# Experts to last attention: moving guest work between the last three iterations

### What does this kernel compute?

```python
xn = layernorm(x)
# s: the last attention ("Full")
q, k, v = (rope(heads(xn @ W.T + b)) for W, b in ((Wq, bq), (Wk, bk), (Wv, bv)))
probs = softmax(q @ k.T / sqrt(8), axis=-1)
s = unrope(probs @ v) @ Wo.T + bo
# f: the experts ("Experts")
z = rms_norm(xn, gamma_x)
logits = einsum('bsd,etd->bset', z, rms_norm(slot_embeds, gamma_slot))
slots = einsum('bsd,bset->betd', z, softmax(logits, axis=1))
done = gelu(slots @ w1) @ w2
f = einsum('bnd,bsn->bsd', done, softmax(logits over all slots))
x = x + s * silu(f)
```

### What was edited?

The guests of the last attention are placed anew. The first batch's heads, parts and values move from iteration 14 to 13 (the values' rotation from 15 to 14); in iteration 15 stand 28 maxima of the first batch instead of 10, spread over eleven places, and the heads of the second batch, which stood among the maxima behind the experts. The synchronizing engine writes the second batch's parts before it waits for the experts' end, and reads the stacks behind that; the constants' rows and the late weights come after the stack reads. New places for guests are cut into the experts' iteration.

```diff
 (Experts.tensor: guests 0 to 12 instead of 0 to 5)
+            guest(b, 2)
             if ahead:
                 look(b + 1, "B", 2)
             if here:
                 across(b, "A", 0)
+            guest(b, 3)
...
-            guest(b, 5)
+            guest(b, 11)
...
+            guest(b, 12)
 (Full)
-    FIRST = 10
+    FIRST = 28
...
+    def sp_out(self, sp, b, s):
+        if b < NB:
+            k = b % 3
+            sp.wait_ge(self.rested, 2 * b + s + 1)
+            sp.wait_ge(self.qk_back[k], self.qk_base[k] + 48 * (b // 3))
+            for n in range(3):
+                to = self.QKD[k, s, :, n] if s == 0 else self.QKD[k, s, n]
+                sp.e.dma_start(to.rearrange("a p t -> p a t"), self.part[:, :, :]).then_inc(self.qk_out[s], 16)
+
+    def sp_back(self, sp, b, s):
+        if b < NB:
+            k, back = b % 3, self.qk_back[b % 3]
+            sp.wait_ge(self.qk_out[s], 48 * (b + 1))
+            sp.wait_ge(self.weighed, 64 * (b - 2))
+            dst = (self.QS, self.KS)[s][k]
+            sp.e.dma_start(dst[0:72, :, :].rearrange("p h t -> p (h t)"), ...).then_inc(back, 16)
...
     (early_sync)
+            if b == 13:
+                self.sp_parts(sp, 0, 0)
             if b == 14:
-                self.sp_parts(sp, 0, 0)
+                self.sp_parts(sp, 0, 1)
             if b == 15:
-                self.sp_parts(sp, 0, 1)
+                self.sp_out(sp, 1, 0)
...
     def sync(self, sp):
+        self.sp_out(sp, 1, 1)
         self.experts.over(sp)
+        self.sp_back(sp, 1, 0)
+        self.sp_back(sp, 1, 1)
+        self.sp_constants(sp, 1)
+        self.sp_constants(sp, 2)
         for dst, src in ((self.WO[:, :], self.late_ins[0]), (self.BO[:, :], self.late_ins[1])):
             sp.e.dma_start(dst, src).then_inc(self.rest_in, 16)
-        self.sp_constants(sp, 1)
-        self.sp_constants(sp, 2)
...
-        other_parts(1, 0)
-        other_parts(1, 1)
...
     (early_gpsimd)
-            if b == 14:
+            if b == 13:
                 self.g_heads(g, 0, place)
                 self.g_first(g, 0, place)
                 self.g_others(g, 0, place)
+            if (b, place) == (14, 0):
+                self.g_values(g, 0)
             if (b, place) == (15, 0):
-                self.g_values(g, 0)
+                self.g_heads(g, 1, 0)
+                self.g_first(g, 1, 0)
+                self.g_others(g, 1, 0)
...
     def early_tensor(self, pe, experts):
+        heads = {0: 0, 1: 1, 6: 2, 8: 3}
+        maxima = {1: (0, 4), 2: (4, 6), 3: (6, 8), 4: (8, 10), 5: (10, 12), 6: (12, 14), 7: (14, 16), 8: (16, 18),
+                  9: (18, 20), 10: (20, 22), 11: (22, 28)}
+        following = {1: 0, 3: 1, 9: 2, 11: 3}
...
+            if b == 13 and place in heads:
+                n = heads[place]
                 pe.wait_ge(self.w, 32 + 96)
                 pe.wait_ge(experts.xt, NB)
-                pe.wait_ge(experts.putx, NB)
-                pe.wait_ge(self.rotated, place)
-                self.pe_heads(pe, 0, place // 2, place % 2, 0)
-            if (b, place) == (14, 5):
+                pe.wait_ge(experts.putx, NB - 1)
+                pe.wait_ge(self.rotated, n)
+                self.pe_heads(pe, 0, n // 2, n % 2, 0)
...
-            if b == 15 and place >= 4:
                 pe.wait_ge(self.vb_put, 1)
+            if b == 15 and place in maxima:
+                pe.wait_ge(experts.putx, NB)
                 pe.wait_ge(experts.exp, 8 * NB)
-                for u in range(4) if place == 4 else range(4, self.FIRST):
+                for u in range(*maxima[place]):
                     self.pe_maximum(pe, 0, u)
+            if b == 15 and place in following:
+                n = following[place]
+                pe.wait_ge(self.rotated, 4 + n)
+                self.pe_heads(pe, 1, n // 2, n % 2, 3)
...
     (early_scalar)
+            if (b, place) == (15, 4):
+                self.a_first(a, 1, 0)
+            if (b, place) == (15, 5):
+                self.a_others(a, 1, 0)
...
     (early_vector)
+        heads = {0: 0, 1: 1, 5: 2, 6: 3}
+        maxima = {1: (0, 4), 2: (4, 6), 3: (6, 10), 4: (10, 14), 5: (14, 16), 6: (16, 22), 7: (22, 28)}
+        following = {1: 0, 3: 1, 6: 2, 7: 3}
...
     (tensor and vector)
         for u in range(self.FIRST, 64):
-            if u == 12:
-                heads(1, 0, 0)
-            if u == 16:
-                heads(1, 0, 1)
-            if u == 28:
-                heads(1, 1, 0)
-            if u == 32:
-                heads(1, 1, 1)
             if u == 36:
                 fold(0, 0)
             maximum(0, u)
```

More of the change, by code:

```diff
@@ L1185, in tensor @@
                 up(b, 0)
+                guest(b, 4)
                 across(b, "A", 1)
+                guest(b, 5)
                 up(b, 1)
-            guest(b, 2)
+            guest(b, 6)
             if norms:
@@ L1194, in tensor @@
                 across(b, "A", 2)
+            guest(b, 7)
             if ahead:
@@ L1200, in tensor @@
                 look(b + 1, "A", 1)
-            guest(b, 3)
+            guest(b, 8)
             if here:
                 up(b, 2)
+                guest(b, 9)
                 up(b, 3)
-            guest(b, 4)
+            guest(b, 10)
             if here:
@@ L1378, in vector @@
                 look(b + 1, "B", 1)
+            root(self.rs, self.vt, 6, 9)
             guest(b, 1)
-            root(self.rs, self.vt, 6, 9)
             if here:
@@ L1521, in sp_constants @@
         sp.e.dma_start(self.KS[j][72:75, :, :].rearrange("p h t -> p (h t)"), self.ones_in).then_inc(self.ones_put, 16)
-    def sp_parts(self, sp, b, s):
[L1524 to L1538, removed]
+    def sp_out(self, sp, b, s):
[12 more added lines that the diff above has]
+            dst = (self.QS, self.KS)[s][k]
+            sp.e.dma_start(dst[0:72, :, :].rearrange("p h t -> p (h t)"),
+                           self.QKD[k, s].rearrange("m a (i h) t -> (m a i) (h t)", i=8)).then_inc(back, 16)
+            if s == 0:
+                sp.e.dma_start(self.QS[k][72:75, :, :].rearrange("p h t -> p (h t)"), self.none_in).then_inc(back, 16)
+    def sp_parts(self, sp, b, s):
+        self.sp_out(sp, b, s)
+        self.sp_back(sp, b, s)
     def early_sync(self, sp):
@@ L1674, in project @@
             g.e.tensor_tensor(self.X1[:, k], self.G[:, k], self.X1[:, k], ALU.add).then_inc(self.x1_put, 1)
[L1676 to L1679, removed]
+        self.g_heads(g, 1, 1)
+        self.g_first(g, 1, 1)
+        self.g_others(g, 1, 1)
         fold(0, 0)
@@ L1717, in early_tensor @@
     def early_tensor(self, pe, experts):
+        heads = {0: 0, 1: 1, 6: 2, 8: 3}
+        maxima = {1: (0, 4), 2: (4, 6), 3: (6, 8), 4: (8, 10), 5: (10, 12), 6: (12, 14), 7: (14, 16), 8: (16, 18),
+                  9: (18, 20), 10: (20, 22), 11: (22, 28)}
+        following = {1: 0, 3: 1, 9: 2, 11: 3}
         def guest(b, place):
-            if b == 14 and place < 4:
+            if b == 13 and place in heads:
+                n = heads[place]
                 pe.wait_ge(self.w, 32 + 96)
                 pe.wait_ge(experts.xt, NB)
-                pe.wait_ge(experts.putx, NB)
-                pe.wait_ge(self.rotated, place)
-                self.pe_heads(pe, 0, place // 2, place % 2, 0)
-            if (b, place) == (14, 5):
+                pe.wait_ge(experts.putx, NB - 1)
+                pe.wait_ge(self.rotated, n)
+                self.pe_heads(pe, 0, n // 2, n % 2, 0)
+            if (b, place) == (13, 11):
                 pe.wait_ge(self.rotated, 4)
                 self.pe_values(pe, 0, 0)
-            if b == 15 and place >= 4:
+            if (b, place) == (13, 12):
                 pe.wait_ge(self.vb_put, 1)
+            if b == 15 and place in maxima:
+                pe.wait_ge(experts.putx, NB)
                 pe.wait_ge(experts.exp, 8 * NB)
-                for u in range(4) if place == 4 else range(4, self.FIRST):
+                for u in range(*maxima[place]):
                     self.pe_maximum(pe, 0, u)
+            if b == 15 and place in following:
+                n = following[place]
+                pe.wait_ge(self.rotated, 4 + n)
+                self.pe_heads(pe, 1, n // 2, n % 2, 3)
         return guest
@@ L1864, in guest @@
         def guest(b, place):
-            if b == 14 and place % 2 == 0:
+            if b == 13 and place in (0, 2):
                 self.a_first(a, 0, place // 2)
-            if b == 14 and place % 2 == 1:
+            if b == 13 and place in (1, 3):
                 self.a_others(a, 0, place // 2)
+            if (b, place) == (15, 4):
+                self.a_first(a, 1, 0)
+            if (b, place) == (15, 5):
+                self.a_others(a, 1, 0)
         return guest
@@ L1903, in gathered @@
             a.e.copy(self.OE[:, :], ps[:, 7, :]).then_inc(self.oe, 1)
-        for s in range(2):
-            first_part(1, s)
-            other_parts(1, s)
+        first_part(1, 1)
+        other_parts(1, 1)
         fold_out(0, 0)
```

(15 more changed lines are left out.)

### What does the profiler show before the change?

The page is one execution under the profiler, slowest core; times in us unless marked ns, Lnnn a source line. Parts: engine busy times, 40 slices in busy tenths (PEclk is TensorE's granted clock), DMA queues, the critical chain, the costliest instruction groups (busy, mean ns, idle before and its releaser), DMA issues.

```text
span 3018.1 us, 55793 instructions
## 1 busy us (share of the span) xinstructions
PE 2795.6 (93%) x20844; PEld 1517.9 (50%) x20844; DVE 2248.2 (74%) x4504; ACT 1799.1 (60%) x4753; POOL 1478.3 (49%) x1899
## 2 busy tenths in 40 slices
PE   5878999998997999998897999998999999999997
PEld 4745666665443666665443666665233333333332
DVE  6558988984668989985577666654888888888882
ACT  4326776765324767765334666653476767777776
POOL 4039989884228989896221111112244344344332
PEclk9889999999998999999998999999899999999999
DMA  6711111111000111111101111002434334344230
GB/s 156 171 63 26 26 38 26 32 32 26 22 4 16 28 36 26 38 26 33 31 1 42 42 42 43 29 18 77 136 85 115 102 100 117 86 112 114 76 87 16
DMA packets 165821, 173.55 MB, mean 58 GB/s; under 512 B 22123, under 2 KB 153365, under 8 KB 161045
## 3 DMA queue, kind: packets, MB, share of 16 engines
q1 hardware_dynamic: 156958, 162.66, 20.4%
q10 hardware_dynamic: 8592, 7.31, 0.8%
HBM read 85.27 MB, written 55.31 MB: 47 GB/s over the span
## 4 chain that ended last, share of the span: by engine, by line
PE 78%; DVE 8%; ACT 7%; issue 4%; POOL 3%; DMA 1%; ACTq 0%; POOLq 0%; SPq 0%; DVEq 0%
PE ps L1780 8%; PE ps L1770 8%; PE ps L104 7%; PE ps L1714 7%; PE ps L568 6%; PE ps L617 4%; PE ps L603 4%; PE ps L635 4%; PE ps L595 3%; PE ps L581 3%; PE ps L870 3%; PE ps L880 3%; PE ps L889 3%; PE ps L1113 2%; ACT l_pm L658 2%
## 5 line engine op out<-in xcount | busy, mean ns | idle before, releaser
L1963 DVE TENSOR_REDUCE h_mx<-ps 128x1 f32<-128x512 f32 x1024 | 647.9, 682 | 87.4 <-PE ps L1714 86.8
L1897 ACT ACTIVATE h_pt<-ps 128x512 f32<-128x512 f32 x1024 | 548.9, 601 | 203.1 <-PE ps L1770 201.5
L658 ACT ACTIVATE l_pm<-ps,l_nmx 128x128 f32<-128x128 f32 x1024 | 360.6, 378 | 204.8 <-DVE l_nmx L738 204.7
L1714 PE MATMUL ps<-h_ks,h_qs 75*128 75x512 bf16 x1024 | 396.1, 389 | 10.8 <-DVE h_mx L1963 5.1
L1770 PE MATMUL ps<-h_qs,h_ks 75*128 75x512 bf16 x1024 | 387.0, 383 | 2.9 <-ACT h_pt L1897 2.6
L543 POOL TENSOR_TENSOR l_t<-l_t 128x1024 f32<-128x1024 f32 x128 | 302.6, 2364 | 49.4 <-DVE l_t L729 49.3
L507 POOL TENSOR_TENSOR l_pm<-l_pm,l_rc 128x1024 f32<-128x1024 f32 x128 | 243.1, 1899 | 118.0 <-DVE l_rc L755 116.4
L568 PE MATMUL ps<-l_wq,R 128*128 128x512 f32 x512 | 248.9, 611 | 29.2 <-DVE l_t L729 29.1
L1780 PE MATMUL ps<-h_pt,h_va 128*32 128x512 f32 x2048 | 272.5, 604 | 0.0
L536 POOL TENSOR_TENSOR l_t<-l_t,l_inv 128x1024 f32<-128x1024 f32 x128 | 243.7, 1904 | 0.0
L1770 PEld LDWEIGHTS ps<-h_qs,h_ks 75*128 75x128 bf16 x1024 | 98.5, 97 | 283.4 <-ACT h_pt L1897 182.1
(11 more groups left out here) (215 smaller groups left out, 5776.7 us busy)
## 6 DMA issues: line engine op xcount, KB each, us to landing
qk_scratch<-h_part SPq DMA_DIRECT2D x96, 384.0 KB, 3.5
h_qs<-qk_scratch SPq DMA_DIRECT2D x16, 1152.0 KB
h_ks<-qk_scratch SPq DMA_DIRECT2D x16, 1152.0 KB
c_w<-in_taps SPq DMA_DIRECT2D x16, 1024.0 KB, 7.5
l_vs<-l_vt SPq DMA_DIRECT2D x32, 512.0 KB, 5.8
l_vs<-l_vt SPq DMA_DIRECT2D x32, 384.0 KB, 3.7
a_xin<-in_x SPq DMA_DIRECT2D x16, 256.0 KB, 5.7
s_scratch<-m_s ACTq DMA_DIRECT2D x16, 256.0 KB, 4.1
```

Of the source, the lines that this page charges most:

```text
L658: ins = a.e.activation(self.PM[:, k, w8, :], ps[:, 4 + half, 128 * (w8 % 4):128 * (w8 % 4) + 128], ACT.Exp, bias=self.nmx[:, k, w8:w8 + 1] ...
L1714: pe.e.matmul(self.k.ps[:, at % 3, :], self.QS[k][:, h, 128 * qt:128 * qt + 128], self.KS[k][:, h, :], start=True, stop=True).then_inc(sel ...
L1897: a.e.activation(self.PT[:, key % 2, j, n, :], ps[:, 3 + at % 3, :], ACT.Exp, scale=1.0 / math.sqrt(8.0)).then_inc(self.exp, 1)
L1963: v.e.tensor_reduce(self.mx[:, b % 2, u:u + 1], self.k.ps[:, at % 3, :], AX, ALU.max, negate=True).then_inc(self.maxed, 1)
```

### What were the times without the change?

| what | value |
|---|---|
| time, median of 3 runs | 3019.41 us (3017.31 to 3021.64) |
| profiled execution, its own time | 3019.95 us |
| its span in the profile | 3018.1 us |
| TensorE busy (PE) | 2795.6 us, 93% |
| VectorE busy (DVE) | 2248.2 us, 74% |
| ScalarE busy (ACT) | 1799.1 us, 60% |
| GpSimd busy (POOL) | 1478.3 us, 49% |
| chain that ended last, by engine | PE 78%, DVE 8%, ACT 7%, issue 4%, POOL 3%, DMA 1% |

### Faster or slower?

Run time stayed within half a per cent, down by 0.23%.

The changed kernel takes 3008.86 us (median of 8 runs, 3006.87 to 3012.29) and the kernel before, run again with it, 3017.03 us (8 runs, 3011.75 to 3021.64). The ratio is 0.9977, with a 95% interval from 0.9968 to 0.9986. The profiled execution took 3009.59 us, its span is 3007.8 us.

What follows compares the result with a forecast made beforehand. The prediction took the seam to wait first, then be bound by VectorE: iteration 15 ends near 2110, 36 maxima take 21 us, so the main loop starts about 9 us earlier and the gain stays; 3010 us, range 3004 to 3016.

Steps and rivals of the forecast that it cites:

- a gain of 9 us: Seam between experts and last attention: main loop starts near 2131 to 2132 against 2140.65, about 9 us less.
- The move from iteration 14 to 13 is neutral: Experts' iterations 13 and 14: both carry the same guests, so moving the first batch's heads counts as neutral.
- The 4.14 us wait goes: Experts' iteration 15: first batch's stacks land about an iteration earlier, so TensorE and VectorE lose their 4.14 us standstill.
- Iteration 15 ends about 5 us later with 18 more maxima and four heads: Experts' iteration 15: 13.4 us more VectorE work, idle time hides 4 to 5, the wait frees 4; ends near 2110.
- 36 maxima stay behind it, 21 us: Behind iteration 15: 36 maxima at 0.59 us, 21 us; main loop can start near 2131 to 2132, against 2140.65.
- The second batch's stack lands near 2126 to 2130, just in time: Behind the experts: second batch's stack, written in 4.87 us and read in 8.82, lands near 2126 to 2130.
- a read of 8.82 us: Second batch's stack, behind the experts: read back in 8.82 us after a write of 4.87 us.
- The gain stays to the end: Main loop: unchanged after its start, so the gain of about 9 us stays to the end.
- The strongest rival of the forecast: After experts: stack reads and constants land 10 us late, iterations 13 and 15 stretch 5 us; about 3026 us; slower: 0.07.

### Why the total came out as forecast though steps of it failed

The forecast was 3010 us, and 3008.86 us was measured, but by luck. It rested on a gain of 9 us between the start of the experts' iteration 13 and the main loop, and that stretch gave 3.0 us: up to the loop's first product of weights with values it was 133.67 us before and 130.71 us after in the first pair of traces, 133.62 and 130.54 us in a second pair, taken on two chips. In a second comparison the changed kernel's median was 3017.98 us, 2.9 us below that of the kernel before beside it (3020.90 us); the ratio is 0.9994, and its 95% interval (0.9985 to 1.0003) includes 1. The rest of the first difference of 8.2 us between the medians isn't shown to come from the change: in the first pair of traces 7.4 of 10.3 us lie ahead of iteration 13, where both kernels issue the same instructions, and in the second pair that part was 0.5 us.

The main cause of what the change itself gave is the preparation of the first batch one iteration earlier. Done alone in the kernel before, it took away the 4.14 us wait for the stacks in iteration 15 and brought the main loop's first product forward by 3.5 us, as much as the whole change. The 28 maxima, the second batch's heads and the new order of transfers together added nothing there. At the second batch's first maximum, about 10 us ahead of that product, they were still worth about 1 us: it came 123.4 us after iteration 13's start before, 120.05 us with the preparation alone, and 119.10 and 118.66 us in two traces of the whole change. The loop's first stretch behind it, with a later rise of TensorE's clock, took that back (below).

Point by point:

- *The move from iteration 14 to 13 is neutral.* Right: iteration 15 begins 57.8 us after iteration 13 in both kernels (2075.04 - 2017.24 and 2067.65 - 2009.85).
- *The 4.14 us wait goes.* Right: with this move alone made in the kernel before, the maxima followed the experts' work with no wait, and iteration 15's output came 3.97 us earlier.
- *Iteration 15 ends about 5 us later with 18 more maxima and four heads.* Near: its output is 6.8 us later (92.72 us after iteration 13's start against 85.96).
- *36 maxima stay behind it, 21 us, so that the main loop can start near 2131 to 2132, about 9 us earlier.* The maxima were nearly right: they took 21.7 us, and the last one ends 115.55 us after iteration 13's start (2125.40 - 2009.85), which in the trace before would be 2132.8. **Here is the step that failed first: it let the main loop start with the last maximum, and named the stack as the only transfer that had to keep up.** The loop's first score also needs the first 32 maxima back from DRAM. Their write of 24 KB took 13.28 us instead of 4.4, issued 0.8 to 4.2 us behind two stack reads of 1,152 KB each, and its readback 4.55 us; TensorE waited 4.09 us. With this trip left out, the first product came 3.1 us earlier and the kernel took 3014.50 us against 3017.98 beside it.
- *The second batch's stack lands near 2126 to 2130, just in time.* Not shown for the stack itself, and the constants behind it were later. In the changed kernel no wait for either shows. With the trip of the maxima left out, the second batch's first maximum waited for the rows of ones: issued 0.7 us behind the key stack's read, they took 17.01 us and landed 117.4 us after iteration 13's start, which in the trace before would be 2134.6, 4.6 us past the later bound of the forecast. The rows that landed last belong to the third batch's stack; one semaphore counts both batches' rows, so the second batch waits for rows that it doesn't read. What separate semaphores would gain was not tried. The forecast started from a read of 8.82 us, measured where the two reads were issued 12.6 us apart; after the change they are 3.4 us apart.
- *The gain stays to the end.* Right behind the first product (867.2 us to the end in both), not ahead of it. From the second batch's first maximum to the first product it is 10.3 us before (2150.91 - 2140.65) and 11.6 us after (2140.56 - 2128.95). The granted clock tells the two apart. TensorE came out of the maxima at 0.50, the lower of its two levels (1.2 GHz), in both. Windows of 2 us (bounds, length, busy by engine with instructions, clock, DMA share, GB/s) show where it rose, first in the kernel before:

```profile
2144.00:2146.00 2.00, 2.00 (x8) 0.74 (x7) 1.77 (x4) 1.10 (x3) 0.17 (x1) 0.67 0.00 0
2146.00:2148.00 2.00, 2.00 (x9) 0.81 (x8) 1.99 (x4) 1.36 (x4) 1.39 (x5) 1.00 0.00 0
```

and after the change:

```profile
2136.00:2138.00 2.00, 2.00 (x6) 0.65 (x5) 1.27 (x2) 0.78 (x2) 0.54 (x1) 0.61 0.00 0
2138.00:2140.00 2.00, 1.86 (x9) 0.63 (x7) 2.00 (x5) 2.00 (x5) 1.25 (x2) 1.00 0.05 12
```

Before, the clock rises some 4 to 5 us behind the second batch's first maximum (2140.65), after the change some 8 to 9 us behind it (2128.95), so more of the loop's first stretch runs at the lower level. This part of the loss, about 1.3 us, is read from the traces; no run changed the clock alone. It came and went with the runs: a second trace of the changed kernel took 11.9 us here, and so did the one with ten of the maxima in iteration 15 instead of 28, where TensorE had not waited for the write at all; with the trip left out, or with the write put ahead of the key stack, it was 10.0 us. What decides when the clock rises was not tried.

The sum of the seam, the stretch from iteration 13 to the first product, then: forecast 9.1 us at the second batch's first maximum (2140.65 less about 2131.5). Of this the last maximum was 1.3 us late (115.55 against 114.26 us after iteration 13's start), the wait for the write cost 3.5 us there (119.10 - 115.55), and the slower first stretch of the loop 1.3 us, which leaves 3.0 us. About 1.9 of the 3.5 us would have gone without the write too: with the trip left out the second batch's first maximum still came only at 117.45 us, when the rows of ones had landed.

The strongest rival of the forecast, that the two stack reads and the constants behind them share the queue and land 10 us late, was closer to the mechanism than the forecast itself. The transfers did hold each other up. In the changed kernel it was the small write that TensorE waited for; with the write left out it was the constants behind the reads. With the write put ahead of the key stack (the first score then 4.3 us earlier) the rows of ones landed last too, and the first product stayed where it was, 130.2 against 130.7 us.

### What carries over to other kernels?

Before work is moved off the engine that seems to bound a seam, list every transfer that must land ahead of the next stage, the small ones too, and ask what will be in flight when each is issued: here the trip of 24 KB to DRAM and back kept the main loop from using what 18 maxima had gained, and the rows of ones behind the stack reads would have kept back a part of it. Do one part of a change alone before the whole; one of the parts here, the earlier preparation, was worth all of it. And cut the spans of two traces at a mark that the change can't have moved: of 10.3 us between these two, 7.4 lay ahead of the change.

### What did the runs show of the hardware?

A small DMA was not spared by standing on another queue. The 24 KB write stands on ScalarE's queue and the stack reads on the synchronizing engine's. It took 4.2 to 4.4 us in the old order of transfers, issued 8.3 us behind a stack read and 0.6 to 1.6 us behind the writes of the parts; 6.5 us issued 11.6 us behind the later of two reads; 7.42 us issued 4.2 us behind one read; and 12.97 and 13.28 us issued 0.8 us behind the later of two. The Trainium skill, page "DMA: Bandwidth & Descriptors", section "Issuing engines are not separate DMA queues", says that transfers started by ScalarE, the synchronizing engine or GpSimd run on the same 16 DMA engines and interleave. These times agree with it.

The stretch ahead of the change is not the same in every execution of the same instructions: iteration 13 starts at 2009.85 us in one of eight traces and between 2017.24 and 2019.04 us in seven. One place that differs is the handover from the second local attention to its feed-forward layer. In the trace before the granted clock is lowered there (window of 20 us),

```profile
1440.00:1460.00 20.00, 14.04 (x213) 10.44 (x206) 8.20 (x14) 9.31 (x37) 3.80 (x2) 0.81 0.00 1
```

and in the trace after it isn't, with the same busy time of TensorE:

```profile
1440.00:1460.00 20.00, 14.05 (x175) 9.16 (x170) 8.17 (x14) 10.05 (x39) 3.79 (x2) 1.00 0.00 1
```

Between that attention's last transpose and the last product of one feed-forward line behind it (L595 and L870, last starts 1453.3 and 1604.1 us before, 1451.4 and 1596.9 after) the traces part by 5.3 of the 7.4 us. In the six other traces, which all start iteration 13 late, the clock of this window is 0.83 to 0.85. What decides which of the two an execution meets was not tried.
